# A graph attention layer on one core: sums by fp32 matmuls in place of three bf16 parts

## The diff under test

The three parts go: `msg_rest`, `msg3`, both subtractions on DVE and both casts on ACT. PE multiplies the fp32 messages with an fp32 one-hot, one matmul per tile. ACT makes that one-hot: it widens the bf16 one-hot of the group into `onehot_f` (`widen_onehot`), after it has stored the sums of the group before. `msg` and `onehot_f` have two buffers each, so the exponential and the widening now wait for the sum of group n - 2. The messages are formed by three instructions, of 3, 3 and 2 tiles, in place of one of 8; the last one counts up `msg_ready`.

```diff
+PIECES = ((0, 3), (3, 6), (6, 8))
...
-        msg = sb("msg", [P, TILES, SW])
-        msg_rest = sb("msg_rest", [P, TILES, SW])
-        msg3 = sb("msg3", [P, 2, 3, TILES, SW], BF16)
+        msg = sb("msg", [P, 2, TILES, SW])
+        onehot_f = sb("onehot_f", [P, 2, TILES, WIN])
...
-                pe.wait_ge(msg_lo_ready, done(n))
+                pe.wait_ge(onehot_widened, done(n))
+                pe.wait_ge(msg_ready, done(n))
                 for t in range(TILES):
-                    for k in range(3):
-                        last = pe.matmul(acc, onehot[:, s % RING, t, :], msg3[:, s % 2, k, t, :],
-                                         start=False, stop=(t == TILES - 1 and k == 2))
+                    last = pe.matmul(acc, onehot_f[:, s % 2, t, :], msg[:, s % 2, t, :],
+                                     start=False, stop=(t == TILES - 1))
...
             def exp_scores(s, n):
                 act.wait_ge(clip_ready, done(n))
-                nc.scalar.activation(msg[:, :, D:SW], clip[:].rearrange("p (t h) -> p t h", h=H), ACT.Exp,
+                act.wait_ge(group_summed, done(n - 2))
+                nc.scalar.activation(msg[:, s % 2, :, D:SW], clip[:].rearrange("p (t h) -> p t h", h=H), ACT.Exp,
                                      scale=DH ** -0.5).then_inc(score_ready, 1)
 
-            def msg_hi(s, n):
...
-            def msg_mid(s, n):
...
+            def widen_onehot(s, n):
+                act.wait_ge(onehot_built, done(n))
+                act.wait_ge(group_summed, done(n - 2))
+                nc.scalar.copy(onehot_f[:, s % 2], onehot[:, s % RING]).then_inc(onehot_widened, 1)
...
                             if edges:
-                                msg_hi(s, n)
                                 if not (start and s == 0):
                                     write_sums(l, 4 * i + s - 1, s - 1, n - 1, start and s == 1)
+                                widen_onehot(s, n)
...
             def messages(s, n):
                 dve.wait_ge(score_ready, done(n))
-                v.tensor_tensor(msg[:, :, 0:D].rearrange("p t (h d) -> p t h d", h=H),
-                                kv[:, s, :, D:2 * D].rearrange("p t (h d) -> p t h d", h=H),
-                                msg[:, :, D:SW].unsqueeze(3).to_broadcast([P, TILES, H, DH]),
-                                ALU.mult).then_inc(msg_ready, 1)
-
-            def msg_rest_of(s, n):
-                dve.wait_ge(msg_hi_ready, done(n))
-                v.tensor_tensor(msg_rest[:], msg[:], msg3[:, s % 2, 0], ALU.subtract).then_inc(msg_rest_ready, 1)
-
-            def msg_lo(s, n):
-                dve.wait_ge(msg_mid_ready, done(n))
-                v.tensor_tensor(msg3[:, s % 2, 2], msg_rest[:], msg3[:, s % 2, 1], ALU.subtract)\
-                    .then_inc(msg_lo_ready, 1)
+                for t0, t1 in PIECES:
+                    last = v.tensor_tensor(msg[:, s % 2, t0:t1, 0:D].rearrange("p t (h d) -> p t h d", h=H),
+                                           kv[:, s, t0:t1, D:2 * D].rearrange("p t (h d) -> p t h d", h=H),
+                                           msg[:, s % 2, t0:t1, D:SW].unsqueeze(3).to_broadcast([P, t1 - t0, H, DH]),
+                                           ALU.mult)
+                last.then_inc(msg_ready, 1)
```

More of the change, by code:

```diff
@@ L271, in gnn @@
         msg_ready = sem("msg_ready")
[L272 to L275, removed]
+        onehot_widened = sem("onehot_widened")
         group_summed = sem("group_summed")
@@ L699, in _ @@
         def _(act):
-            for done_by_act in (onehot_t_ready, score_ready, msg_hi_ready, msg_mid_ready, carry_ready, attn_t_ready, h1_t_ready,
+            for done_by_act in (onehot_t_ready, score_ready, onehot_widened, carry_ready, attn_t_ready, h1_t_ready,
                                 relu_ready, h2_t_ready, kvq_staged, c_squared, c_h_kept, c_h_t_ready, c_kvq_ready):
@@ L748, in exp_scores @@
                 act.wait_ge(clip_ready, done(n))
-                nc.scalar.activation(msg[:, :, D:SW], clip[:].rearrange("p (t h) -> p t h", h=H), ACT.Exp,
+                act.wait_ge(group_summed, done(n - 2))
+                nc.scalar.activation(msg[:, s % 2, :, D:SW], clip[:].rearrange("p (t h) -> p t h", h=H), ACT.Exp,
                                      scale=DH ** -0.5).then_inc(score_ready, 1)
-            def msg_hi(s, n):
-                act.wait_ge(msg_ready, done(n))
-                nc.scalar.copy(msg3[:, s % 2, 0], msg[:]).then_inc(msg_hi_ready, 1)
-            def msg_mid(s, n):
-                act.wait_ge(msg_rest_ready, done(n))
-                nc.scalar.copy(msg3[:, s % 2, 1], msg_rest[:]).then_inc(msg_mid_ready, 1)
+            def widen_onehot(s, n):
+                act.wait_ge(onehot_built, done(n))
+                act.wait_ge(group_summed, done(n - 2))
+                nc.scalar.copy(onehot_f[:, s % 2], onehot[:, s % RING]).then_inc(onehot_widened, 1)
             def write_sums(l, g, s, n, first_write=False):
@@ L826, in one_pass @@
                                 copy_onehot_t(s + 1, n + 1)
-                                if not (start and s == 0):
-                                    msg_mid(s - 1, n - 1)
                                 exp_scores(s, n)
-                            if not edges and first and s == 0:
-                                msg_mid(RING - 1, (l + 1) * GROUPS - 1)
                             if second and s == 0:
@@ L892, in _ @@
             for done_by_dve in (src_staged, onehot_built, carry_onehot_built, key_used, query_used, logit_ready,
-                                clip_ready, msg_ready, msg_rest_ready, msg_lo_ready, attn_ready, attn_used, h1_ready,
+                                clip_ready, msg_ready, attn_ready, attn_used, h1_ready,
                                 h2_ready, q_split_ready, divide_step, norm1_step, norm2_step, split_step, c_step, c_centered, c_h_ready, c_split_step,
@@ L1210, in one_pass @@
                             n = l * GROUPS + 4 * i + s
-                            behind = not (start and s == 0)
                             def items(gap):
@@ L1224, in one_pass @@
                             items(0)
-                            if behind:
-                                msg_rest_of(s - 1, n - 1)
                             items(1)
@@ L1231, in one_pass @@
                             items(3)
-                            if behind:
-                                msg_lo(s - 1, n - 1)
                             clip_logits(n)
@@ L1251, in _ @@
                     one_pass(ITERS - 1, last_pass=True)
-                    msg_rest_of(RING - 1, (l + 1) * GROUPS - 1)
-                    msg_lo(RING - 1, (l + 1) * GROUPS - 1)
                     one_pass(ITERS, edges=False, w=QUAD)
```

## The computation

```python
Qh = (h @ wq).reshape(n, H, DH); Kh = ...; Vh = ...        # H = 4 heads of DH = 16
Eh = (edge_attr @ we).reshape(-1, H, DH)
s = jnp.sum(Kh[src] * Qh[dst] * Eh, axis=-1, keepdims=True) / np.sqrt(DH)
score = jnp.exp(jnp.clip(s, -5.0, 5.0))
msg = Vh[src] * score
wV = jax.ops.segment_sum(msg, dst, num_segments=n)
Z = jax.ops.segment_sum(score, dst, num_segments=n)
h_attn = (wV / (Z + 1e-06)).reshape(n, D)
h1 = layer_norm(h + (h_attn @ wo + bo), g1, be1)
...
return layer_norm(h1 + ffn, g2, be2)
```

## The kernel as it stood

| | |
|---|---|
| median of three timed runs | 4279.1 us (4278.5 to 4279.96) |
| the profiled execution, from its first to its last instruction | 4287.6 us |
| POOL busy | 3131.1 us, 73% |
| DVE busy | 2868.9 us, 67% |
| PE busy (matmuls) | 2806.4 us, 65% |
| PE busy (weight loads, beside the matmuls) | 2549.7 us, 59% |
| ACT busy | 1217.9 us, 28% |
| mean granted TensorE clock | 0.574 of full speed |
| DMA | 374.35 MB, mean 87 GB/s |

### Profiler output for the unedited kernel

The page is one execution under the profiler, slowest core; times in us unless marked ns, Lnnn a source line. Parts: engine busy times, 40 slices in busy tenths (PEclk is TensorE's granted clock), DMA queues, the critical chain, the costliest instruction groups (busy, mean ns, idle before and its releaser), DMA issues.

```text
span 4287.6 us, 91605 instructions
## 1 busy us (share of the span) xinstructions
PE 2806.4 (65%) x27691; PEld 2549.7 (59%) x27691; DVE 2868.9 (67%) x8830; ACT 1217.9 (28%) x2426; POOL 3131.1 (73%) x3139
## 2 busy tenths in 40 slices
PE   5567767776776777777746665666666566656654
PEld 3566666666666666666646565655565565656554
DVE  7566676667666666766645666666666666666666
ACT  4222222222232322222212222222222222222222
POOL 1777777777777777777737777777777777777773
PEclk8555565555555555555555556565656656565556
DMA  5333333333333333333323333333333333333231
GB/s 175 112 88 84 92 87 87 85 88 89 84 89 84 92 86 86 86 88 89 81 88 82 86 80 87 83 85 84 82 86 80 89 81 84 84 83 86 80 89 42
DMA packets 322163, 374.35 MB, mean 87 GB/s; under 512 B 188513, under 2 KB 220386, under 8 KB 321986
## 3 DMA queue, kind: packets, MB, share of 16 engines
q0 software_dynamic: 100032, 205.07, 18.3%
q1 hardware_dynamic: 150914, 145.68, 12.3%
q10 hardware_dynamic: 71168, 23.01, 2.1%
HBM read 332.18 MB, written 41.28 MB: 87 GB/s over the span
## 4 chain that ended last, share of the span: by engine, by line
POOL 72%; issue 22%; DVE 2%; PE 1%; POOLq 1%; DMA 1%; SPq 0%; ACT 0%; DVEq 0%; ACTq 0%
POOL kv L465 72%; POOLq L463 0%; POOLq L461 0%; DMA kv<-kv_table,src_slot 0%; DMA q_table<-zeros 0%; PE hid_bank L539 0%; PE e_bank L618 0%; PE acc_bank L599 0%; DMA q_table<-c_split 0%; DVE c_h L953 0%; PE q_bank L618 0%; DVE rstd L930 0%; DVE ssq L929 0%; PE e_bank L544 0%; PE no_bank L526 0%
## 5 line engine op out<-in xcount | busy, mean ns | idle before, releaser
L465 POOL DMA_INDIRECT kv<-kv_table,src_slot x3126 | 3127.3, 1000 | 1102.4 <-issue 1010.7
L578 PE MATMUL e_bank<-we_sb,attr 128*128 128x128 f32 x3136 | 789.3, 432 | 1147.5 <-DVE prod L1138 1137.7
L578 PEld LDWEIGHTS e_bank<-we_sb,attr 128*128 128x128 f32 x3136 | 685.6, 322 | 1218.0 <-issue 1207.5
L1138 DVE TENSOR_TENSOR prod<-kv,e_bank 128x512 f32<-128x512 f32 x392 | 269.3, 687 | 1118.3 <-DMA kv<-kv_table,src_slot 1118.3
L599 PE MATMUL acc_bank<-msg,onehot 128*80 128x68 bf16 x9408 | 679.1, 254 | 237.4 <-DVE msg L1169 237.4
L599 PEld LDWEIGHTS acc_bank<-msg,onehot 128*80 128x80 bf16 x9408 | 626.6, 174 | 304.1 <-DVE msg L1169 302.0
L745 ACT COPY onehot_t<-t_bank 80x1024 bf16<-80x1024 bf16 x393 | 396.1, 1008 | 524.1 <-PE t_bank L571 392.7
L588 PEld LDWEIGHTS q_bank<-q_win,onehot_t 80*128 80x128 bf16 x9408 | 497.4, 127 | 64.6 <-issue 64.4
L588 PE MATMUL q_bank<-q_win,onehot_t 80*128 80x64 bf16 x9408 | 529.3, 232 | 0.0
L758 ACT CAST msg<-msg_rest 128x544 bf16<-128x544 f32 x392 | 252.8, 645 | 953.0 <-DVE msg_rest L1165 952.9
L754 ACT CAST msg<-msg 128x544 bf16<-128x544 f32 x392 | 252.8, 645 | 550.9 <-DVE msg L1158 549.8
(11 more groups left out here) (134 smaller groups left out, 2623.7 us busy)
## 6 DMA issues: line engine op xcount, KB each, us to landing
attr<-in_edge_attr_t SPq DMA_DIRECT2D x392, 256.0 KB, 2.8
kv<-kv_table,src_slot POOLq DMA_INDIRECT x3126
q_win<-q_table SPq DMA_DIRECT2D x392, 30.0 KB
sums<-carry ACTq DMA_DIRECT2D x392, 21.2 KB
sums<-zeros SPq DMA_DIRECT2D x8, 850.0 KB, 6.7
nsum<-sums SPq DMA_DIRECT2D x94, 68.0 KB
kv_table<-kvq ACTq DMA_DIRECT2D x47, 128.0 KB, 2.3
q_table<-q_split ACTq DMA_DIRECT2D x47, 96.0 KB, 1.8
```

The lines of the kernel that those rows point to most:

```text
L465: nc.gpsimd.indirect_dma_start(out=kv[:, s, t, :], out_offset=None, in_=kv_table[l][:, :], in_offset=bass.IndirectOffsetOnAxis(ap=src_slot ...
L578: last = pe.matmul(e_bank[:, t::TILES // 2, :], attr[:, s, t * P:(t + 1) * P], we_sb[:, l, :], start=True, stop=True)
L1138: v.tensor_tensor(prod[:], kv[:, s, :, 0:D], e_bank[:], ALU.mult).then_inc(key_used, 1)
```

## Expected

POOL's gathers were taken to bound the kernel: 4287.6 us profiled, less 170 of holds, plus 90 put back by the message pieces, gives 4207.6; less 8.5 to the median, 4199 us, forecast range 4165 to 4240.

## Measured

New time over old: 0.9675, so faster.

The changed kernel takes 4139.6 us (median of four runs, 4138.0 to 4141.4) beside 4278.8 for the kernel before in the same comparison: a ratio of 0.9675, 95% interval 0.9662 to 0.9688. It lies in the wider range, 4120 to 4262, because that one took in the first rival, in which gathers are let in between the pieces: its 4131 is 9 us away. All times here are of the faster of two states of the chip, except that one of the four runs with the one-hot's row in SBUF took 4306 us in the slower state; its ratio leaves that run out.

A forecast was written before the change was run, and what follows sets the result against it.

The forecast's parts named there:

- the wider range: 4120 to 4262 us for the whole kernel, taking in the forecast, gathers let in between pieces, and part of longer holds.
- the first rival: Gathers at the message pieces: let in between them or missing them, 22 us of holds, 4131 us; chance 0.25.
- The gathers set the end: POOL's 3126 gathers: one every 1.251 us undisturbed, 3911 us in all; other engines two thirds busy or less.
- Two subtractions with two SBUF operands hold gathers, and their holds go: DVE's L1165 and L1169: gathers starting during them wait until 0.125 us before their end; all 170 us taken off.
- the 170 us: Gather busy time in the kernel before, 3127.3 us, beyond 3126 median gathers of 0.946 us; read as holds by DVE.
- the rival of 4279: DVE's subtractions hold nothing, so long gathers have another reason and stay as long: 4279 us; chance 0.04.
- Where the messages stand: Messages on DVE come earlier in the group: +3.39, +5.50 and +4.36 us in the first, second and third groups.
- The sum on PE costs 2.4 us and is covered: Eight fp32 matmuls take 2.4 us, 0.6 more a group; PE idles 2.9 us a group at L578, so cost 0.
- What is put back by the pieces: Holds at the three message pieces: 0.92 us a pass of four groups, 90 us over 98 passes; bounds 0 to 280.
- that rule: A gather arriving late in the message pieces is held to 0.715 us, when the last piece releases it.
- a sign of being wrong: Listed under what would show it wrong: long gathers that end behind a first or second message piece.
- The 8.5 us that were taken off for the median: Profiled span of the kernel before, 4287.6 us, lies 8.5 above the runs' median, 4279.1; subtracted from the 4207.6 sum.

The follow-up runs named there:

- the one-hot's row in SBUF: The changed kernel with the one-hot's row of numbers read from SBUF in place of PSUM; 4206.4 us, ratio 0.9832.
- the two idle versions: The changed kernel plus two unused 560-column DVE subtractions per group: both operands in SBUF 4234.4 us, ratio 0.9880; one in PSUM 4154.0 us, ratio 0.9698.
- The rows with L1048: Trace rows of the changed kernel with the messages formed by one instruction of 8 tiles in place of three pieces; 4194.3 us, ratio 0.9787.
- the version with PSUM: The changed kernel plus two unused 560-column DVE subtractions per group, one operand of each in PSUM; 4154.0 us, ratio 0.9698.
- the one-buffer run: The changed kernel with one buffer each of messages and fp32 one-hot, the exponential waiting for the sum of group n - 1; 4130.1 us, ratio 0.9632.

## Review

### Why the prediction was right, and where it missed

*The gathers set the end:* right. 145.9 of 149.7 us are gather time, and doubling PE's sum or taking the second buffers away changes nothing for the worse.

*Two subtractions with two SBUF operands hold gathers, and their holds go:* right, and now shown by the two idle versions (holds 119 and 39.5 us) and by the one-hot's row (95 against 21). Not all of the 170 us were theirs: by the instruction whose end each long gather waited for, 119 us belong to L1165 and L1169, 48 to the messages (with L967), 5 to L1053. The Trainium skill, page "SBUF — State Buffer", section "Who interferes with whom", states that a DVE instruction with two SBUF inputs contends with a GpSimd instruction that reads SBUF; these runs agree. The inference of the same section that a tensor_tensor doesn't stall descriptor generation, which made the rival of 4279, doesn't hold for these gathers: 4234 against 4154 us with only an operand's place changed.

*Where the messages stand:* right. In the pass shown they start 3.47, 5.55 and 4.41 us after L1129, where 3.39, 5.50 and 4.36 were worked out; for the fourth group, 4.51, only a hold was taken. The places of the gathers came out for most passes, not for the one shown: over all passes the median gather that meets the pieces starts 0.14, 0.52 and 0.46 us into them in the first three groups, where 0.11, 0.50 to 0.62 and 0.51 were worked out.

*The sum on PE costs 2.4 us and is covered:* right, 2.34 us where the granted clock was 0.50, and 1.61 where it was 0.80.

*What is put back by the pieces:* this step failed. It read "I take it that a gather which arrives late in the pieces is held to 0.715", 0.92 us a pass and 90 us in all. Measured are 21 us, 0.21 a pass: 0.06, 0.06, 0.05 and 0.03 us on the mean in the four groups, where 0.33, 0.16, 0.21 and 0.22 were taken. In the pass shown, that rule would give 0.40, 0.63, 0.58 and 0.32 for the four gathers, 1.9 us; they lost 0.17, 0.15, 0.09 and 0.10, 0.5 us. The late gather at 1986.89 would by the rule have lost 0.24 us, and lost 0.02. Each went on at the end of the piece that it met, which the prediction had named as a sign of being wrong. In the profiled span, 4207.6 was worked out and 4137.9 measured, 70 us less, of which 90 - 21 = 69 are this step. The 8.5 us that were taken off for the median have no counterpart: the changed kernel's profiled span is 1.7 us below its median, so the time was forecast 59 us too high and not 70. The rule was taken from one pair, L1158 and L967 in the earlier trace rows, and the pair of the earlier trace rows spoke against it. The rows with L1048, and those of the third group, show that a gather isn't held through the next instruction just because it comes late. The first rival, with the chance of 0.25, was the true case in the changed kernel, in its mechanism and nearly in its sum (22 us of holds, 21 measured), and the forecast should have been weighted by the two pairs alike, or have asked what is special in L967. That the time lies in the range at all is owed to the room left for that rival.

*What stays open:* why a late gather waits for the split step (L967; L968, L959 and L958 in other kernels) as well. The step writes bf16 and follows a cast in the same gaps; neither property was tried by itself. In the changed kernel the step is still there, and no gather is longer than 1139 ns, but in that group none starts between 0.38 and 0.76 us into the pieces. In the idle versions 33 and 31 gathers, and with eight pieces 4, waited through the step. In the version with PSUM, gathers that start only 0.33 to 0.38 us in did so, while in the changed kernel those that start 0.31 to 0.37 in are let in behind the second piece. So no starting place that holds in every run divides the two.

### What to carry to other kernels

Where indirect DMAs issued by GpSimd set the end, look at what VectorE reads while one is being issued: of two operands, put one in PSUM where that is cheap (10 us of holds remained, against 89 with both in SBUF in one piece), and otherwise cut the long instructions, so that a gather mostly gets in behind the piece it meets. Work taken off a waiting engine is worth only what it does to the engine that sets the end; here two of three savings of the change (PE's products, ACT's casts) show as idle time. Before a rule is built on one pair of rows, find a second pair with another follower.

### What the runs showed of the hardware

- A held gather goes on about 0.125 us before the recorded end of the DVE instruction that it met, for instructions of 0.28 to 0.82 us alike, and ends 0.82 us after it. In the kernel before, 715 of the 716 gathers that are over 0.03 us longer than the median end 0.81 to 0.84 us after a DVE instruction with both operands in SBUF.
- Between pieces the yielding can go the other way. In the one-buffer run a gather starts 0.03 us into the pieces, takes 0.94 us, and the three pieces take 0.90 in place of 0.82: there DVE lost some 0.08 us and the gather nothing.
- The mean granted clock of PE was 0.574 of full speed in the kernel before, 0.687 in the changed one and 0.803 with the sum done twice. With the sum done twice PE was busy 128 us longer in all (2755.8 and 2627.3 us), and its idle time ahead of the edge projection was 127 us shorter. No run here was made to show what sets the clock.
